# An adaptive-norm transformer block: identity transposes in TensorE's waits at the begin, weights' low parts ahead of statistics, and a reordered last tile of the FFN

**Profile.** One profiled execution on the slowest core, in us unless ns is written; L12 is line 12 of the kernel. 1 busy time (PEld: TensorE's weight loads), 2 busy tenths in 40 slices (PEclk: granted clock), 3 DMA queues, 4 the chain that ended last, 5 costly groups with the idle time before them and its releaser, 6 DMA issues.

```text
span 1701.7 us, 38697 instructions
## 1 busy us (share of the span) xinstructions
PE 1637.6 (96%) x15370; PEld 808.6 (48%) x15370; DVE 1592.1 (94%) x1726; ACT 1363.5 (80%) x2488; POOL 780.6 (46%) x1627
## 2 busy tenths in 40 slices
PE   7999999999999999999999999999999999999997
PEld 6743333333333333664333333333333379999996
DVE  7889999999999999769999999999999879988887
ACT  5389999999999999538999999999999933333332
POOL 3024444444444445303544454566645447545542
PEclk9999999999999999999999999999999999999999
DMA  6102111112111112411111112111111544544420
GB/s 225 70 2 71 51 51 48 45 45 63 56 51 52 46 45 75 154 50 34 46 51 47 45 45 68 52 51 51 45 44 46 156 129 124 154 124 156 141 66 19
DMA packets 83103, 123.15 MB, mean 72 GB/s; under 512 B 4706, under 2 KB 69098, under 8 KB 82922
## 3 DMA queue, kind: packets, MB, share of 16 engines
q1 hardware_dynamic: 82506, 120.15, 22.4%
q10 hardware_dynamic: 416, 0.53, 0.1%
HBM read 74.52 MB, written 46.15 MB: 71 GB/s over the span
## 4 chain that ended last, share of the span: by engine, by line
DVE 65%; PE 29%; ACT 2%; issue 2%; POOL 1%; DMA 1%; SPq 0%; DVEq 0%; POOLq 0%; ACTq 0%
DVE nm L1047 60%; PE acc L431 11%; PE slot L431 10%; PE acc L592 5%; ACT e_sb L790 2%; PE slot L646 1%; DVE ost L1060 1%; PE slot L563 1%; DVE v_sb L1008 1%; DMA qk_parts<-e_sb 0%; PE acc L623 0%; DVE qs L1114 0%; DVE e_sb L1102 0%; DVE e_sb L1121 0%; DVE w_xn L952 0%
## 5 line engine op out<-in xcount | busy, mean ns | idle before, releaser
L1047 DVE TENSOR_REDUCE nm<-slot 128x1 f32<-128x1024 f32 x1024 | 1166.0, 1212 | 8.4 <-PE slot L563 6.2
L790 ACT ACTIVATE e_sb<-slot,nm 128x1024 f32<-128x1024 f32 x1024 | 1137.3, 1113 | 23.4 <-DVE nm L1047 18.5
L592 PE MATMUL acc<-e_sb,vp 64*64 64x512 f32 x8192 | 1060.7, 594 | 6.7 <-DVE ost L1060 4.7
L563 PE MATMUL slot<-stq,stk 64*64 64x512 f16 x4096 | 412.0, 388 | 21.6 <-ACT e_sb L790 21.6
L563 PEld LDWEIGHTS slot<-stq,stk 64*64 64x64 f16 x4096 | 117.7, 103 | 626.7 <-ACT e_sb L790 588.4
L592 PEld LDWEIGHTS acc<-e_sb,vp 64*64 64x64 f32 x8192 | 283.3, 132 | 188.4 <-issue 74.2
L1281 POOL TENSOR_TENSOR dlt<-nm 128x4 f32<-128x4 f32 x128 | 25.7, 201 | 424.7 <-DVE nm L1047 424.7
L790 ACT ACTIVATION_READ_ACCUMULATOR e_sb<-slot,nm 128x1 f32 x1024 | 199.7, 195 | 0.0
L1272 POOL TENSOR_TENSOR vp<-v_sb,fac 128x512 f32<-128x512 f32 x128 | 133.5, 1043 | 10.0
L1258 POOL TENSOR_TENSOR rtot<-tot,mone 128x4 f32<-128x4 f32 x128 | 132.7, 1037 | 10.1
L1252 POOL TENSOR_TENSOR wsum<-cor,ssum 128x8 f32<-128x8 f32 x128 | 26.0, 203 | 233.7 <-ACT cor L818 233.7
(11 more groups left out here) (176 smaller groups left out, 1920.4 us busy)
## 6 DMA issues: line engine op xcount, KB each, us to landing
o_r<-o_heads SPq DMA_DIRECT2D x32, 1024.0 KB, 7.5
stk<-qk_parts SPq DMA_DIRECT2D x128, 128.0 KB
o_heads<-ost_hi SPq DMA_DIRECT2D x64, 256.0 KB, 3.3
o_heads<-ost SPq DMA_DIRECT2D x64, 256.0 KB, 3.9
v_sb<-in_x SPq DMA_DIRECT2D x16, 512.0 KB, 8.1
qk_parts<-e_sb SPq DMA_DIRECT2D x32, 256.0 KB, 2.4
stq<-qk_parts SPq DMA_DIRECT2D x128, 64.0 KB
out<-e_sb SPq DMA_DIRECT2D x32, 128.0 KB, 1.8
```

Of the source, the lines that this page charges most:

```text
L563: mm = pe.matmul(slot[s][side * VD:(side + 1) * VD, c * 512:(c + 1) * 512], stk[c * 64:c * 64 + 64, h % 2, i * P + side * VD:i * P + (side ...
L592: mm = pe.matmul(acc[half * VD:(half + 1) * VD, c * 512:(c + 1) * 512], vp[rows, g % 3, gi, half, :], e_v[rows, j % ERING, n0:n0 + 512], s ...
L790: act.activation(e_v[:, j % ERING, half * 1024:(half + 1) * 1024], slot[u % 3][:, :], ACT.Exp, bias=nm[:, g % 4, i, half:half + 1], accum_ ...
L1047: dve.tensor_reduce(nm[:, g % 4, i, half:half + 1], slot[u % 3][:, :], AX.X, ALU.max, negate=True).then_inc(maxed.sem)
```

**Timings so far.**

| what | before |
|---|---|
| median time of 3 runs | 1703.69 us (1703.46 to 1704.46) |
| time of the profiled execution | 1703.01 us |
| its span in the trace | 1701.7 us |
| TensorE (PE) busy | 1637.6 us (96%) |
| VectorE (DVE) busy | 1592.1 us (94%) |
| ScalarE (ACT) busy | 1363.5 us (80%) |
| GpSimd (POOL) busy | 780.6 us (46%) |
| chain that ended last, by engine | DVE 65%, PE 29%, ACT 2%, issue 2% |

**Reference program.**

```python
mod = (silu(c) @ wmod).reshape(2, 6, 1, 256)
sa, ca, ga, sb, cb, gb = (mod[:, i] for i in range(6))   # ga, gb pushed to |.| >= 0.25
h = layernorm(x) * (1 + ca) + sa                   # x: [2, 2048, 256]
q, k, v = h @ wq, h @ wk, h @ wv                   # 16 heads, key width 16, value width 64
attn = softmax(q k^T / 4, axis=1)                  # over the query index
x = x + ga * (attn @ v) @ wo
h = layernorm(x) * (1 + cb) + sb
# fp4_linear quantizes input and weight to FP4 in blocks of 16, then multiplies
x = x + gb * fp4_linear(silu(fp4_linear(h, w_gate)) * fp4_linear(h, w_up), w_down)  # hidden width 704
```

**Patch.** Begin: TensorE transposes the unit matrix 26 times before the modulation products, 6 times after them and 14 times after the bound. The loads of token groups 1 to 3, and all that follow them on the same queue, are issued only once the first part of the modulation weights is there. The squares of wq and wk move from GpSimd to ScalarE. VectorE takes the statistics of group 1 after the weights' low parts rather than ahead of the modulation columns.

End of the FFN: the down products of tile 31 go to columns 0 to 255 of `acc`. In step 34 TensorE transposes the hidden values of tile 30, then the unit matrix 30 times, then the hidden values of tile 31, and only then makes the down products of tile 30. VectorE makes the low part of tile 30 after it has snapped tile 31 to the grid, not before.

```diff
--- before.py
+++ after.py
@@ -236,6 +236,10 @@
 
         proj = [slot[i][:, 0:D] for i in range(3)] + [acc[:, 0:D]] * (TILES - 3)
 
+        def down_at(i):
+
+            return acc[:, 512:512 + D] if i + 1 < TILES else acc[:, 0:D]
+
         def mix_range(i):
 
             return 0 if 0 <= i - 3 < TILES else F, F + D if 0 <= i - 1 < TILES else F
@@ -357,6 +361,7 @@
         def sync_program():
             load_x(0, 0)
             load_qk_weights()
+            sp.wait_ge(*got_mod.past(0))
             for g in range(1, NG):
                 load_x(0, g)
             sp.dma_start(wv_s[:, :, :], wv.rearrange("(k p) n -> p k n", p=P)).then_inc(got_wv.sem, 16)
@@ -431,6 +436,11 @@
                     mm = pe.matmul(o, a, w, start=(n == 0 and m == 0), stop=(n == len(pairs) - 1 and m == 2))
             return mm
 
+        def idle_turns(o, n):
+
+            for _ in range(n):
+                pe.transpose(o[:, 0:P], ident[:, :], ident[:, :])
+
         def turn_tokens(b, g):
             z = slot[g % 2]
             pe.wait_ge(*normalised(b, g))
@@ -523,6 +533,7 @@
             if b == 0:
                 turn_tokens(0, 0)
                 bounds()
+                idle_turns(acc, 14)
             for g in range(NG):
                 pe.wait_ge(*tok_low.past(b * NG + g))
                 if b == 0 and g == 0:
@@ -630,9 +641,11 @@
             pe.wait_ge(*hq_low.past(i))
             if i % NT == 0:
                 pe.wait_ge(*wdb_low.past(b))
-            if i:
+            if i == TILES - 1:
+                pe.wait_ge(*x2_made.past(TILES - 1))
+            elif i:
                 pe.wait_ge(*out_made.past(i - 1))
-            products(acc[:, 512:512 + D], [(hqT_lo[:, i % 2, c, :], hqT_hi[i % 2][:, c // 2, c % 2 * P:(c % 2 + 1) * P], wdb_lo[b][:, c, :],
+            products(down_at(i), [(hqT_lo[:, i % 2, c, :], hqT_hi[i % 2][:, c // 2, c % 2 * P:(c % 2 + 1) * P], wdb_lo[b][:, c, :],
                                             wdb_hi[b][:, c, :]) for c in range(FCH)]).then_inc(down_mm.sem)
 
         def turn_h(i):
@@ -663,6 +676,8 @@
                 mm.then_inc((up_mm if w else gate_mm).sem)
 
         def tensor_program():
+            pe.wait_ge(*made_ident.past(1))
+            idle_turns(acc, 26)
             pe.wait_ge(*got_mod.past(0))
             pe.wait_ge(*c_silu.past(0))
             for j in range(4):
@@ -670,6 +685,7 @@
                     mm = pe.matmul(slot[2][:, 2 * j:2 * j + 2], wm[:, k, j * P:(j + 1) * P], sc4[:, 1, k, :],
                                    start=(k == 0), stop=(k == 1))
             mm.then_inc(mod_mm.sem)
+            idle_turns(acc, 6)
             for b in range(B):
                 prepare_pe(b)
                 for j in range(JT + LAG):
@@ -696,8 +712,12 @@
             for i in range(2, TILES + 4):
                 if i <= TILES + 1:
                     turn_x(i - 2)
-                if i >= 4:
+                if 4 <= i <= TILES + 2:
                     turn_h(i - 4)
+                if i == TILES + 2:
+                    pe.wait_ge(*hid_mul.past(TILES - 1))
+                    idle_turns(slot[0], 30)
+                    turn_h(TILES - 1)
                 if i + 1 < TILES:
                     project(i + 1)
                 if i <= TILES + 1:
@@ -751,6 +771,8 @@
                 act.wait_ge(*got_qkw.past(0))
                 high(wq_hi[:, :, :], wq_s[:, :, :])
                 high(wk_hi[:, :, :], wk_s[:, :, :]).then_inc(wqk_high.sem)
+                act.activation(wsq[0], wq_s[:, :, :], ACT.Square)
+                act.activation(wsq[1], wk_s[:, :, :], ACT.Square).then_inc(wsq_made.sem)
                 take_tokens(0, 0)
             else:
                 act.wait_ge(*attended.past(b * JT - 1))
@@ -1013,6 +1035,7 @@
                 dve.wait_ge(*wsq_made.past(0))
                 low(dve, wq_lo[:, :, :], wq_s[:, :, :], wq_hi[:, :, :])
                 low(dve, wk_lo[:, :, :], wk_s[:, :, :], wk_hi[:, :, :]).then_inc(wqk_low.sem)
+                stats(0, 1)
                 low_tokens(0, 0)
                 normalise(0, 1)
                 level()
@@ -1144,7 +1167,7 @@
             dve.wait_ge(*down_mm.past(i))
             if i >= 3:
                 dve.wait_ge(*out_out[i % 3].past(i // 3 - 1))
-            dve.tensor_tensor(outb[:, i % 3, :], x2_r[:, i % 7, :], acc[:, 512:512 + D], ALU.add).then_inc(out_made.sem)
+            dve.tensor_tensor(outb[:, i % 3, :], x2_r[:, i % 7, :], down_at(i), ALU.add).then_inc(out_made.sem)
 
         def split_down_dve(b):
             dve.wait_ge(*wdb_high.past(b))
@@ -1158,7 +1181,6 @@
             dve.tensor_tensor(sc4[:, 1], sc4[:, 0], sc4[:, 3], ALU.mult).then_inc(c_silu.sem)
             stats(0, 0)
             normalise(0, 0)
-            stats(0, 1)
             dve.wait_ge(*mod_mm.past(0))
             dve.tensor_copy(sa[:, :, :], slot[2][:, 0:4].rearrange("p (k b) -> p k b", b=B))
             dve.tensor_scalar(a1[:, :, :], slot[2][:, 4:8].rearrange("p (k b) -> p k b", b=B),
@@ -1178,7 +1200,7 @@
                     mix_normalise(i)
                 if i <= TILES + 1:
                     low_x(i - 2)
-                if 4 <= i < TILES + 4:
+                if 4 <= i < TILES + 4 and i != TILES + 2:
                     low_h(i - 4)
                 if i >= 5:
                     finish(i - 5)
@@ -1186,6 +1208,8 @@
                     token_moments(i + 1)
                 if i <= TILES + 2:
                     mix_snap(i)
+                if i == TILES + 2:
+                    low_h(i - 4)
                 if i == 3:
                     split_down_dve(0)
                 if i == NT:
@@ -1353,9 +1377,6 @@
             pool.memset(wdT[:, FCH - 1, :], 0.0)
             pool.memset(mhalf[:, :], -0.5).then_inc(made_half.sem)
             inverse_root(0, 0)
-            pool.wait_ge(*got_qkw.past(0))
-            pool.tensor_tensor(wsq[0], wq_s[:, :, :], wq_s[:, :, :], ALU.mult)
-            pool.tensor_tensor(wsq[1], wk_s[:, :, :], wk_s[:, :, :], ALU.mult).then_inc(wsq_made.sem)
             for b in range(B):
                 prepare_pool(b)
                 attend_pool(b)
```

**Outcome.** Change in run time: -0.35%.

| what | before | after |
|---|---|---|
| median, first series (7 runs each) | 1703.69 us (1702.58 to 1706.80) | 1697.24 us (1696.32 to 1700.96) |
| ratio after/before, 95% interval | | 0.9965 (0.9956 to 0.9974) |
| median, later series (10 and 6 runs) | 1703.29 us (1701.63 to 1704.53) | 1698.54 us (1696.16 to 1700.30) |
| ratio after/before, 95% interval | | 0.9969 (0.9957 to 0.9981) |
| time of the profiled execution, first series | 1703.01 us | 1700.96 us |

By the ratios the changed kernel is 5 to 6 us faster. Its profiled execution was the slowest of its seven, so what it shows is not what the median shows: this has to be kept in mind for the begin.

The account below looks back on a forecast made before the run. Attention and steady FFN fill most of the span unchanged; a chain through all engines bounds the first 28 us and last 18 us. 1703.7 - 3.0 (begin) - 2.1 (end) = 1698.6 us; predicted 1698.5 us, range 1696.3 to 1701.3.

Parts of the forecast that it names:

- 3.0 us at the begin: First 28 us: of 4.8 us gained (2.4 us earlier start, 2.4 us full pace), only 3.0 us expected to reach the end.
- 2.1 us at the end: Last 18 us: down products at 2.4 GHz, 1.6 us, and GpSimd's step about 0.5 us earlier; together 2.1 us.
- forecast near 25: Begin: the products of group 1 start near 25 us instead of 27.89.
- 1.6 us less, as forecast: End: transposes and tile 30's down products keep TensorE at 2.4 GHz for the last down products, 3.72 us before: 1.6 us.
- 0.5 us, as forecast: End: taking tile 30's low part after the snap lets GpSimd's 1.40 us step begin about 0.5 us earlier.
- The down products of tile 30 fill the wait for tile 31: End: tile 30's down products fill the wait and end just when tile 31's low part is ready; no separate size.
- The normalisation beside GpSimd's squares: Begin: normalisation takes 2.81 us while GpSimd squares weights; without that neighbour, half of it estimated.
- The first query products near 15 us: Begin: shorter normalisation and group 1's statistics out of the way start the first query products about 2.4 us earlier.
- Full pace by the first products: Begin: identity transposes bring TensorE to full pace by the first query products, twelve taking 5.48 us before: another 2.4 us.
- the opposite outcome: Half-pace transposes block real work (14 some 3 us), loads delay group 1's statistics: begin loses 3 us, 1705 us; slower 0.05.
- the limit where I had put it: Begin: group 1's statistics and VectorE's and ScalarE's work on groups 1 and 2 limit before group 1's products, near 25 us.

**Why the prediction was right, and which of its steps did not hold.**

I forecast 1698.5 us, from 1703.7 less 3.0 us at the begin and 2.1 us at the end. The changed kernel took 1697.24 us in one series (ratio 0.9965, 0.9956 to 0.9974) and 1698.54 us in a later one (0.9969, 0.9957 to 0.9981). The end went as forecast. The begin didn't in the two profiled executions (the products of group 1 at 28.14 and 26.54 us, forecast near 25), and 1.1 to 1.5 us of the gain lie near 710 us, where I had forecast nothing; that the sum fits so well is in part luck.

**Main cause.** The gain has three parts: 2.2 us at the end, up to 2.7 us at the begin, which an execution has in full only if TensorE keeps its pace there, and 1.1 to 1.5 us near 710 us, which come with the begin's transposes. The end is worth 2.2 us, in every trace that has all of it: from the last gate and up products to the last addition 19.22 us before, 16.97 to 17.00 us after; with this part alone the kernel took 1700.20 against 1703.01 us. The rest, about 3 us by the ratios (0.9985 with the end alone, 0.9965 and 0.9969 with all), comes with both halves of the begin together, the new order and the identity transposes. With the end and only the order the kernel took 1699.81 us, with the end and only the transposes 1700.39 us, and neither differs from the end alone by more than its interval. The time is lowest when TensorE keeps the 2.4 GHz level through the begin: when the waits and two-column products there were filled up with more transposes, the clock read 1.00 throughout the profiled execution and the kernel took 1696.19 us, within half a microsecond.

Where the time lies in one profiled execution of each kernel (us; each column starts where the one before it ends; "values" are the last twelve value products ahead of the second attention, near 743 us, and "turns" the six transposes after the wait near 1390 us):

| kernel | start of group 1's products | to the values | to the turns | to the last gate and up products | to the last addition |
|---|---|---|---|---|---|
| before | 27.89 | 716.10 | 651.52 | 284.73 | 19.22 |
| end alone | 27.21 | 715.78 | 651.73 | 284.74 | 17.00 |
| end and new order | 26.41 | 715.81 | 651.80 | 284.74 | 17.00 |
| end and transposes, old order | 28.80 | 714.22 | 651.74 | 284.74 | 16.99 |
| changed, without the 30 near the end | 27.15 | 714.70 | 651.62 | 284.74 | 18.36 |
| changed, first series | 28.14 | 714.61 | 651.64 | 286.01 | 16.99 |
| changed, later series | 26.54 | 714.65 | 651.57 | 286.08 | 16.99 |
| changed, begin filled more densely | 25.15 | 715.08 | 650.27 | 284.76 | 16.97 |

The first column holds what the begin was changed for, at most 2.74 us. In the second one all five kernels with identity transposes at the begin are faster than all three without them, by 0.7 to 1.9 us. It comes in near 710 us, where ScalarE waits for a transfer that writes parts of the second entry's q and k to memory and so frees their buffer. In the three without transposes it took 6.92, 6.55 and 6.55 us, and ScalarE waited 2.83 to 3.25 us; in the changed kernel it took 5.39 and 5.44 us, with waits of 1.68 and 1.73 us. Before and after:

```profile
707.89 6.92 DMA qk_parts<-e_sb
```

```profile
708.18 5.39 DMA qk_parts<-e_sb
```

In the three slower ones a packet of the queue that the view calls instruction falls into this stretch (704 to 715 us, DMA queues of the kernel before), in the five others none does:

```profile
q8 instruction: 1, 0.02, 0.5%
```

That the transposes at the begin move this packet, and that the packet makes the transfer slow, fits the eight traces and was not tested. In the third column the densely filled kernel alone is faster, by 1.25 to 1.53 us. TensorE waits 2.6 us there, behind the value products; in the seven other executions the clock then fell to 0.50 for a few microseconds, in this one it didn't (before, then densely filled, over the first transposes behind the wait):

```profile
750.00:752.00 2.00, 2.00 (x12) 1.41 (x14) 0.00 (x0) 1.61 (x6) 0.00 (x0) 0.50 0.12 49
```

```profile
746.00:748.00 2.00, 2.00 (x20) 1.35 (x19) 0.56 (x1) 1.71 (x6) 0.00 (x0) 1.00 0.18 59
```

The fourth column has 1.3 us for one more such fall in each profiled execution of the changed kernel. An estimate from these rows for an execution of the changed kernel whose begin gains as much as the densely filled one, without a fall in the fourth column: 2.7 us, 1.0 to 1.4 us and 2.2 us, together 5.9 to 6.3 us, where the medians of the first series differ by 6.45 us.

**The time and the mean clock.** Of the 13 executions of the changed kernel the six with a mean granted clock of 0.997 or more took 1696.16 to 1697.30 us, the seven with less 1698.24 to 1700.96 us. The mean doesn't say where the clock was low. Half clock for the 10 to 14 us that the begin had it in the two profiled executions takes 0.003 to 0.004 off the mean, an estimate, so the five at 0.998 and 0.999 can't have lost it there for so long. An execution whose pace never rose at the begin would read 1.00 there too; that these five are none is argued from their times alone.

**The end: 2.1 us forecast, 2.23 us measured.** The terms held. The last down products, 3.72 us at the 1.2 GHz level before, run in the second half of a block of 36 that takes 4.29 us, so 18 of them take 2.15 us: 1.6 us less, as forecast. GpSimd's scaling starts 10.37 us behind the last gate and up products instead of 10.87: 0.5 us, as forecast. The down products of tile 30 fill the wait for tile 31. The 30 transposes are needed: without them the granted clock fell to 0.50 while TensorE waited, the 36 products took 4.98 us and the six transposes of tile 31 took 1.51 instead of 0.87 us, together 1.37 us in the trace. Ahead of that run I had put the loss at 2 us and more, as if the clock stayed down; it came back by itself about 3 us after the work had begun again.

**The normalisation beside GpSimd's squares: half its time, as forecast.** The four took 2.81 us with the squares on GpSimd and 1.38 or 1.39 us without, in each trace. The Trainium skill, page "GPSIMD Engine Reference", section "8. Key points", says that GpSimd shares its SBUF interfaces with VectorE and contends with some of its instructions. The two durations agree with that; which of the page's conditions holds here no run shows.

**The first query products near 15 us: no.** I forecast that the new order would let them start about 2.4 us earlier than 17.40 us. With the order alone they started at 16.85 us, and with the begin filled densely at 16.02 us. What the sum left out is the way of group 0 from the transposes to the products: in the run with the order alone ScalarE's two passes over the group (1.45 and 1.35 us) and VectorE's low part (1.24 us) stand there one after the other, and they became the limit.

**Full pace by the first products: the half-true step.** I took it that the transposes would bring TensorE to full pace before the first query products, near 15 us. They did bring it, at 4.7 us in one profiled execution and at 6.4 us in the other, where the distance of their starts went from 0.21 to 0.11 us. But the pace didn't stay. In one profiled execution the granted clock fell to 0.50 between 7 and 9 us, in the other between 9 and 11 us, in both behind the modulation products, which have two columns each (in the first after a wait of 0.94 us ahead of them too), stayed down through the bound, whose products have two columns as well, and it came back only around 20 to 22 us. There the fourteen transposes behind the bound lay on the path with 3.09 us, which is the cost that the prediction had named for the opposite outcome. The first products started at 19.05 and 17.59 us and those of group 1 at 28.14 and 26.54 us, against 27.89 before: -0.25 and +1.35 us of gain instead of 3.0. Without any transposes at the begin group 1 started at 26.41 us: an execution that loses the pace is no better off there for them. These single starts carry an uncertainty of the size of a small step: two kernels with the old begin differ by 0.7 us (27.89 and 27.21). What I had forecast, 25 us, is what the denser filling reached: 25.15 us, a gain of 2.74 us, with the limit where I had put it, in VectorE's work on groups 1 and 2. So the size was right for the case that keeps its pace, and the changed kernel is such a case only in part of its executions. That those at 1696 to 1697 us are the ones whose begin kept the pace is inferred from their mean clock and time; none of them was profiled.

The Trainium skill, page "TensorE: Matmul & The Clock Gate", Part 1, says that the same kernel has different numbers of slow matmuls at its start from run to run. The traces agree: of the 26 identity transposes at the start of one kernel's two profiled executions, the first sixteen or so ran at half pace in one (up to 4.7 us) and all but the last few in the other (up to 6.4 us). Part 4 of the same page says that full rate "doesn't engage" for TensorE's transpose mode. The traces here differ, and decide for this kernel's form, which they record as matmuls, float32 with a float32 identity: nothing but identity transposes ran from 1.51 us on, and their pace doubled, at 4.7 us in one execution and at 6.4 us in the other.

**What is left open.** The full change came out about 1 us better than forecast in the first series and right on it in the later one. Part of the spread of all kernels here isn't from the begin or the end at all (see the last section), so I don't assign that microsecond. The cause of the 1.1 to 1.5 us near 710 us is open. The three parts of the new order (squares on ScalarE, statistics of group 1 later, later loads) were never run apart, nor was the own accumulator range of the last tile.

**What to carry to other kernels.**

Here TensorE's pace in a stretch of short waits had to be held, not only brought up once: fill between the thin products too, and look at several executions, because one profile can show the case in which it failed. Compare profiles stretch by stretch over the whole span: an edit at the begin also went with 1.1 to 1.5 us at 710 us. Fillers that may run at half pace must not stand directly in front of work on the path, or few of them; they cost 3.1 us for fourteen when the pace was gone. And a serial end can be shortened by giving the last unit its own accumulator, so that the previous unit's products run inside the wait right ahead of the last ones.

**What the runs showed of the hardware that I had not expected.**

- The granted clock also fell in the middle of the FFN, in some executions and not in others of the same code. In the profiled execution of the changed kernel in the first series TensorE waited for GpSimd near 1390 us, and the transposes and down products after it took 1.54 and 3.55 us; in that of the kernel before 0.87 and 2.87 us. That is 1.35 us, and the clock of the stretch reads

```profile
1394.00:1398.00 4.00, 3.61 (x19) 3.61 (x20) 3.66 (x6) 2.24 (x3) 3.02 (x7) 0.58 0.02 4
```

- In its profiled execution of the later series the same happened near 1525 us, where 24 gate and up products took 5.67 us instead of 4.10. The kernel before has both waits as well; its 35 executions in one series ran from 1699.70 to 1707.10 us with mean clocks from 0.998 to 0.994. The profiled execution with the denser begin has no fall anywhere, and of its five executions four have a mean clock of 1.0 and one 0.999. Why it escapes them is not settled; so its whole 7.1 us can't be put down to the begin and the end.
- A transfer of 256 KB near 710 us took 6.55 to 6.92 us in the three kernels without identity transposes at the begin, 700 us earlier, and 5.39 to 5.51 us in four of the five with them (in the fifth the chain of waits doesn't pass it). Single executions of each kernel agree in this, so it looks like a property of the kernel and not of the execution.
- Until its first recorded change in an execution the granted clock reads 1.00, whatever the pace: the kernel before read 1.00 at 17 us, where 512-column products stood 0.43 us apart, and 1.00 at 28 us, where they stood 0.23 us apart.
